# The norms' small constant from a third statistics triple instead of an addition on VectorE

### Which function is being tuned?

```python
def _layernorm(x, axis=-1, eps=1e-05):
    m = jnp.mean(x, axis=axis, keepdims=True)
    v = jnp.var(x, axis=axis, keepdims=True)
    return (x - m) / jnp.sqrt(v + eps)

x = _layernorm(x + gru_gnn(x, adj))            # 3 gated iterations
x = _layernorm(x + normed_attention(x, adj))   # linear attention, rows over their norm
x = _layernorm(x + head_attention(x, adj))     # 8 heads, masked softmax, inner norm with gain and offset
x = _layernorm(x + graph_attention(x, adj))    # additive scores, leaky relu, softmax, elu
```

### What does the change do?

The statistics tile holds nine numbers a row instead of six. The last three are written once at the start by GpSimd: 0, 0 and 256 times the constant (D * EPS). The merge on VectorE reads all three triples, and the power on GpSimd reads the merged variance in place of `vareps`. The addition at L1018 and its signal are gone.

```diff
-        stats = sb("stats", [P, 5, GB, 6])
+        stats = sb("stats", [P, 5, GB, 9])
-        vareps, rstd = sb("vareps", [P, 6, GB]), sb("rstd", [P, 6, GB])
+        rstd = sb("rstd", [P, 6, GB])
...
+            pool.memset(stats[:, :, :, 6:8], 0.0).then_inc(consts.sem, 1)
+            pool.memset(stats[:, :, :, 8:9], D * EPS).then_inc(consts.sem, 1)
...
                 if step == "ln":
-                    s, n = ln_sig("ln_ve", k)
-                    wait(pool, s, g, n + 1)
-                    pool.tensor_tensor(rstd[:, k, :], vareps[:, k, :], half[:, 0:GB], ALU.pow)\
+                    s, n = ln_sig("ln_aggr", k)
+                    wait(pool, s, g, n + GB)
+                    pool.tensor_tensor(rstd[:, k, :], meanvar[:, k, :, 1], half[:, 0:GB], ALU.pow)\
                         .then_inc(ln_sig("ln_rstd", k)[0].sem, 1)
...
-                        dve.bn_stats(out=stats[:, k, b, :], in_=norm_of[k][0][:, b, :]).then_inc(st.sem, 1)
+                        dve.bn_stats(out=stats[:, k, b, 0:6], in_=norm_of[k][0][:, b, :]).then_inc(st.sem, 1)
                     gate(dve, st, g, n + GB)
                     ag, n = ln_sig("ln_aggr", k)
                     for b in range(GB):
                         dve.bn_aggr(out=meanvar[:, k, b, :], in_=stats[:, k, b, :]).then_inc(ag.sem, 1)
-                    wait(dve, ag, g, n + GB)
-                    dve.tensor_scalar(vareps[:, k, :], meanvar[:, k, :, 1], EPS, None, ALU.add)\
-                        .then_inc(ln_sig("ln_ve", k)[0].sem, 1)
```

More of the change, by code:

```diff
@@ L242, in build @@
                                   sig("end_ps", len(END_TILES)))
-        LN_NAMES = (("ln_stats", GB), ("ln_aggr", GB), ("ln_ve", 1), ("ln_rstd", 1), ("ln_out", GB))
+        LN_NAMES = (("ln_stats", GB), ("ln_aggr", GB), ("ln_rstd", 1), ("ln_out", GB))
         ln_lin = {n: sig("lin_" + n, 2 * c) for n, c in LN_NAMES}
@@ L330, in build @@
         GNN_WEIGHTS = 6
+        CONSTS = 5
         WT = [(adjT, "adj", ADJ_SCALE, N), (UG, "u3", W_SCALE, D), (WR, "wr", W_SCALE, D), (WH, "wh", W_SCALE, D),
@@ L444, in _ @@
             pool.memset(half[:, :], -0.5).then_inc(consts.sem, 1)
-            pool.wait_ge(consts.sem, 2)
+            pool.memset(stats[:, :, :, 6:8], 0.0).then_inc(consts.sem, 1)
+            pool.memset(stats[:, :, :, 8:9], D * EPS).then_inc(consts.sem, 1)
+            pool.wait_ge(consts.sem, CONSTS - 1)
             pool.affine_select(out=ident[:, :], in_=ident[:, :], compare_op=ALU.not_equal, fill=1.0, base=0,
                                pattern=[[-1, P]], channel_multiplier=1).then_inc(consts.sem, 1)
-            pool.wait_ge(consts.sem, 3)
+            pool.wait_ge(consts.sem, CONSTS)
             def gru(step, it, g):
@@ L550, in rows_lo @@
                 return r
-            pe.wait_ge(consts.sem, 3)
+            pe.wait_ge(consts.sem, CONSTS)
             src = dict(stage, wr=wr_f, wzr=wzr_f, wh=wh_f)
```

### What does the profiler show before the change?

One profiled execution on the slowest core, in us unless ns is written; L12 is line 12 of the kernel. 1 busy time (PEld: TensorE's weight loads), 2 busy tenths in 40 slices (PEclk: granted clock), 3 DMA queues, 4 the chain that ended last, 5 costly groups with the idle time before them and its releaser, 6 DMA issues. The chain is left out here.

```text
span 1626.4 us, 39770 instructions
## 1 busy us (share of the span) xinstructions
PE 1426.5 (88%) x14113; PEld 1204.1 (74%) x14113; DVE 1347.9 (83%) x3035; ACT 1032.2 (63%) x2895; POOL 800.1 (49%) x743
## 2 busy tenths in 40 slices
PE   4898999999999999999999999999999999997652
PEld 3787777778778777887788777877877788775431
DVE  4356888889888988898889888988898889888664
ACT  3456776666667766666777666667776666665431
POOL 1343555555545555555455555554555555544212
PEclk9999999999999999999999999999999999998765
DMA  5001011111110111111101111111011111000000
GB/s 154 14 21 27 20 40 40 40 40 35 32 31 23 40 40 40 40 35 32 34 20 40 40 40 40 34 32 32 23 40 40 40 40 34 26 22 20 27 26 13
DMA packets 93045, 57.32 MB, mean 35 GB/s; under 512 B 15601, under 2 KB 91889, under 8 KB 92913
## 3 DMA queue, kind: packets, MB, share of 16 engines
q1 hardware_dynamic: 92912, 55.31, 12.1%
HBM read 21.70 MB, written 8.39 MB: 18 GB/s over the span
## 5 line engine op out<-in xcount | busy, mean ns | idle before, releaser
L477 POOL TENSOR_TENSOR rstd<-vareps,half 128x2 f32<-128x2 f32 x160 | 134.8, 842 | 295.3 <-DVE vareps L1018 292.2
L882 ACT ACTIVATE ex<-sm,nmax 128x128 f32<-128x128 f32 x512 | 199.0, 395 | 6.1 <-DVE nmax L1080 5.1
L1078 DVE TENSOR_TENSOR sm<-ST,no_edge 128x512 f32<-128x512 f32 x128 | 87.7, 685 | 36.3 <-PE ST L722 36.3
L726 PE MATMUL ST<-ident,ex 128*128 128x128 f32 x512 | 83.6, 288 | 31.2 <-ACT ex L882 26.4
L882 ACT ACTIVATION_READ_ACCUMULATOR ex<-sm,nmax 128x1 f32 x512 | 98.8, 193 | 0.0
L726 PEld LDWEIGHTS ST<-ident,ex 128*128 128x128 f32 x512 | 57.4, 145 | 49.1 <-DVE sm L1078 28.8
L1080 DVE TENSOR_REDUCE nmax<-sm 128x4 f32<-128x512 f32 x128 | 87.8, 686 | 4.4
L919 DVE SCALAR_TENSOR_TENSOR pTs_lo<-ST,pTs_hi 128x512 f16<-128x512 f32 x128 | 84.9, 683 | 7.1 <-ACT pTs_hi L784 7.1
L462 POOL TENSOR_TENSOR rhTs_e_lo<-rh_e,rhTs_e_hi 128x512 f16<-128x512 f32 x48 | 63.4, 1320 | 54.0 <-ACT rhTs_e_hi L833 54.0
L466 POOL TENSOR_TENSOR cand_o<-cand_o,hT_o 128x512 f32<-128x512 f32 x48 | 61.1, 1272 | 57.2 <-ACT cand_o L843 57.2
L466 POOL TENSOR_TENSOR cand_e<-cand_e,hT_e 128x512 f32<-128x512 f32 x48 | 61.1, 1272 | 56.0 <-ACT cand_e L843 56.0
(11 more groups left out here) (328 smaller groups left out, 5707.0 us busy)
## 6 DMA issues: line engine op xcount, KB each, us to landing
qst<-q2s_hi SPq DMA_DIRECT2D x256, 32.0 KB, 1.9
kst<-k2s_hi SPq DMA_DIRECT2D x256, 32.0 KB, 1.9
out_x<-y_end SPq DMA_DIRECT2D x32, 256.0 KB, 2.2
x_in_e<-in_x SPq DMA_DIRECT2D x16, 256.0 KB, 3.0
x_keep_e<-in_x SPq DMA_DIRECT2D x16, 256.0 KB, 2.9
x_in_o<-in_x SPq DMA_DIRECT2D x16, 256.0 KB, 2.9
x_keep_o<-in_x SPq DMA_DIRECT2D x16, 256.0 KB, 3.1
qst<-q2s_lo SPq DMA_DIRECT2D x128, 32.0 KB, 1.9
```

The lines of the kernel that those rows point to most:

```text
L477: pool.tensor_tensor(rstd[:, k, :], vareps[:, k, :], half[:, 0:GB], ALU.pow)\
L726: r = pe.transpose(t[:, j * N:(j + 1) * N], ex[:, k % 4, j * N:(j + 1) * N], ident[:, :])
L882: r = act.activation(ex[:, k % 4, j * N:(j + 1) * N], sm[:, k % 2, j * N:(j + 1) * N], ACT.Exp, bias=nmax[:, k, j:j + 1], accum_out=rsum[: ...
L1078: dve.tensor_tensor(smv, cut(t, HC), mb, ALU.add).then_inc(sm_f.sem, 1)
```

### How fast was the old version?

| what | value |
|---|---|
| three timed runs | 1628.61, 1634.89, 1637.86 us (median 1634.89) |
| the profiled execution | 1628.53 us, its span 1626.4 us |
| busy over the span | PE 1426.5 (88%), DVE 1347.9 (83%), ACT 1032.2 (63%), POOL 800.1 (49%) us |
| busy from 400 to 1000 us, mean of each 100 us | PE 93.14, DVE 89.43, ACT 68.69, POOL 53.60; granted clock 1.00 in each |
| PE's named waits from 500 to 1300 us | 51.7 us in all (18.9 + 11.8 + 8.4 + 4.9 + 4.4 + 3.3) |
| POOL before `rstd` (L477), whole span | idle 292.2 us, waiting for `vareps` |
| a new group of two graphs | about every 47 us (17 of one step of a group in 800 us) |

### Faster or slower?

New time over old: 0.9863, so faster.

The changed kernel takes 1610.61 us (median of 6 runs, 1608.28 to 1614.16) where the kernel before takes 1634.61 us (6 runs): a ratio of 0.9863, 95% interval 0.984 to 0.9886, or 24 us less. The profiled execution took 1608.28 us, its span 1606.2 us.

A forecast was written before the change was run, and what follows sets the result against it. TensorE, 93% busy, was taken to bound the kernel, waiting for work through a nearly full VectorE. Gains of 0.35 and 0.3 us a group, 0.65 times 32 groups, make 21 us: from 1635 to 1614 us, between 1594 and 1633.

The forecast's parts named there:

- What is freed: On VectorE: 160 additions removed, 54.4 us busy and some 5.6 us idle before them, 60 us in all, 1.9 a group.
- The merge was taken as free: Merges on VectorE read nine numbers instead of six; at 165 ns for six, nothing was counted for that.
- The long addition does not count: Addition before k2s_lo, over a microsecond: SyncE's queue takes the first k copy 4 us after k2s_lo, so TensorE's largest wait stays.
- What reaches the end: On the path to TensorE: 0.35 us a group from short additions plus 0.3 from other waits, 0.65 us a group together.
- the two short additions ahead of `q2s_lo`: On VectorE before q2s_lo: their removal reaches TensorE's largest wait, about 0.35 us a group.
- the waits for the heads' output, the gated state and the softmax: TensorE's waits for o_n, the gated state and the softmax may give another 0.3 us a group together.
- Who sets the pace: In the steady part: TensorE, 93% busy at full clock, sets the pace, losing 51.7 us of 800 to short waits.
- The way to the other side: GpSimd's and VectorE's work meets in more places: 0.5 us more a group, 16 us, ending at 1651 us; chance of slower 0.07.

### Why was the prediction right?

The main cause of the measured 24 us: three short additions in each group stood on VectorE ahead of the low part of q (`q2s_lo`), and from there a row of 24 copies on SyncE's queue leads without a gap to the next scores. From the start of the scores to the first copy it is 28.82 us in the kernel before and 28.15 in the changed one (medians of 31 rounds). With those three put back alone it is 28.88 again and the kernel took 1629.84 us, ratio 0.9988 to the kernel before; with the other two put back alone 28.15 and 1608.29 us, ratio 0.9848, where the whole change gives 0.9863. The three take 20 us of VectorE's time, the two take 40 us.

Point by point:

- **What is freed.** 60 us of VectorE were counted (54.4 busy, 5.6 idle before). VectorE's busy time fell by 45.8 us net. The merge was taken as free; it went from 165 to 174 ns, 2.9 us in all. And the long addition's microsecond turned into a wait for ScalarE in front of `k2s_lo`: 28.0 us idle over the span where there were 3.6.
- **The long addition does not count.** It was said that its microsecond ends at SyncE's queue, which is still busy with q's copies. This held exactly: with it and the short addition of the norm behind it put back, the kernel took 1608.29 us; `k2s_lo` was done at least 4.1 us before the queue came to it in every group.
- **What reaches the end.** The sum was 0.35 us a group through the two short additions ahead of `q2s_lo`, and 0.3 us through the waits for the heads' output, the gated state and the softmax. The traces show 0.25 and 0.21 us for the two, and 0.20 us for a third, that of the attention's norm (k = 1), seen again in the wait for the gated state (9.3 us in 800 before, 6.2 after, 0.18 a group): 0.66 us, against 0.65 predicted. The split was off: the heads' output and the softmax gave nothing (8.4 and 11.8 us of waits before, 8.9 and 12.1 after), and one short addition with the idle time around it is worth 0.20 to 0.25 us where 0.17 had been taken. That the whole came out right is in part luck: a third short addition ahead of `q2s_lo` was not counted, and waits that gave nothing stood in for it. 21 us were predicted, 1614 against 1610.61 us. The whole traces agree with the size: the mean period fell by 0.59 us (46.38 to 45.80), and the two profiled executions are 20.3 us apart.
- **Who sets the pace.** "TensorE sets the pace" did not hold, though TensorE is not far from it. It is 93% busy, but what closes the loop is the queue of copies: in every round the scores start 0.13 to 0.14 us after the last copy has landed. One more copy a group, 0.64 us of the queue's time, brought the kernel to 1635.93 us, 25 us more: 0.64 us times 32 is 20, and the rest came with a granted clock that fell more often. TensorE waits about 1.1 us a group for the copies (18.9 us in 800 before, 19.8 after), the same before and after, because the work ahead of it and the queue moved together; so a row of copies shorter by more than that would probably leave TensorE as the limit (an estimate from these waits, not tested). Nor is its busy share a floor: with the same 14113 matmuls its busy time fell from 1426.5 to 1413.1 us; which of its records became shorter was not followed up.
- **The way to the other side** was that GpSimd's and VectorE's work would meet in more places and cost 0.5 us a group on the path. It did not come: the mean of the power on GpSimd fell from 842 to 764 ns, and of VectorE's instructions `ln_o`, which applies the inner norm, rose by 20 to 33 ns a piece, 1103 to 1123 and 1076 to 1109.
- **Order against latency.** With all five additions on VectorE and nobody waiting for them, the kernel took 1631.85 us, ratio 0.999 to the kernel before. So it is the turn on VectorE that costs, not that the power waited for it.

### What carries over to other kernels?

An instruction's price is its place: look for the hand-over that closes the loop (here `q2s_lo`, behind which a serial row of copies leads to the next round), and count only what stands ahead of it on its engine. Its duration says little: 40 us of additions behind that point were free, 20 us ahead of it were worth about 1.2% of the time. A named wait that stays the same before and after can still be the one that ends the loop; to find it, count both traces from the same event and see at which instruction they part.

### What did the runs show of the hardware?

- **The long addition is a matter of who starts first.** It touches two numbers a partition and takes 0.17 us alone; in the kernel before 28 of 160 took over 1 us. In the run with the additions of the 8-head layer's inner norm and the norm behind it put back, it started 0.05 us after a GpSimd subtraction (713.92 against 713.87) and took 1.13 us, to within 0.03 us of that one's end. In the run with all five additions put back and read by nobody, it started 0.02 us ahead of the like GpSimd subtraction, and took 0.17 us:

```profile
768.72 0.17 DVE L1024 TENSOR_SCALAR vareps<-meanvar 128x2 f32<-128x2 f32 x1
...
768.74 1.16 POOL L463 TENSOR_TENSOR hTs_o_lo<-hT_o,hTs_o_hi 128x512 f16<-128x512 f32 x1
```

  The Trainium skill, "SBUF — State Buffer", section "Who interferes with whom", says that VectorE and GpSimd share one pair of ports, that a VectorE instruction in a two-port mode (`tensor_scalar` can be one) contends for it, and that whoever issues first has it for the whole instruction; these two rows agree with it. `q2s_lo` and the other low parts, which read PSUM, kept their 0.68 us beside GpSimd's work.
- **Small copies queue at their issuer.** A 32 KB copy between tiles holds SyncE's queue for 0.60 us, 0.64 us from one to the next (medians), and one or two in nearly every row up to 1.9 us from one to the next. So 24 of them make a row of 15 to 17 us in which the share of the DMA engines is low (0.20 in the window from 596 to 600 us).
- **A wait can cost twice.** In the run with one more copy TensorE's idle time before the scores grew by 0.56 us. The trace of that run has eight drops of the granted clock to 0.50 (of 2.4 GHz, so 1.2 GHz) between 150 and 1300 us, where that of the changed kernel has one. Each made the way from the scores to the first copy 1.1 to 1.5 us longer. The length of the wait alone does not decide it: one of 1.77 us (at 553.96) had a drop behind it, those of 2.24 (at 415.13) and 2.67 us (at 320.23) had none.
